# An attention and quantised feed-forward kernel: bf16 parts written once per pair, other owners for the clears, and a new order

### Which function is being tuned?

```python
# x, ctx: (64, 64 channels, 256 positions), f32; 8 heads of 8 dims, softmax over 256 positions
x = x + xattn(layernorm(x), ctx)
x = x + ffn(layernorm(x))          # layernorm over the 256 positions

def xattn(x, c):
    q, k, v = Wq @ x + bq, Wk @ c + bk, Wv @ c + bv     # per batch
    q, k = rope(q, 4), rope(k, 4)                       # first 4 of a head's 8 dims
    p = softmax(q @ k.T / sqrt(8))                      # per head, 256 x 256
    return Wo @ (p @ v) + bo

def ffn(x):                                             # widths 256 -> 1024 -> 256
    inter = silu(mx(x) @ mx4(w_gate).T) * (mx(x) @ mx4(w_up).T)
    return mx(inter) @ mx4(w_down).T                    # mx: blocks of 32, shared power of two
```

### What does the change do?

ScalarE writes each part once, in a buffer of 2 x 3 rows per channel in place of 12, with one instruction for high and one for middle; the DMAs to the scratch write the repeated rows, six per pair in place of four. The scratch is laid out by Q and K. VectorE clears the rows from 96 up of k_stack and of two slots of q_stack ahead of its loop; GpSimd clears the other two slots of q_stack. The ones rows are loaded at step 16 in place of 67, and the first scores wait for them. For batches 4 to 7 a fourth DMA writes zeros over rows 96 to 98 of the q_stack slot. Layernorm subtracts the mean itself, and its negation on VectorE goes. The table of the order is new in nearly every line (306 steps in place of 303); a few of its lines are shown. Matmuls keep 96 and 99 rows.

```diff
-Q_HIGH, Q_MIDDLE = slice(2, 5), slice(1, 6, 4)
-K_HIGH, K_MIDDLE = slice(6, 9), slice(9, 12, 2)
-HIGH, MIDDLE, LOW = slice(2, 7, 4), slice(1, 10, 8), slice(0, 11, 10)
 Q, K = 0, 1
-
-
-ROWS_OF = {Q: (slice(2, 5), slice(1, 6, 4), slice(0, 1)), K: (slice(0, 3), slice(3, 6, 2), slice(4, 5))}
+LOW, MIDDLE, HIGH = range(PARTS)
+
+
+ROWS_OF = {Q: {HIGH: slice(2, 5), MIDDLE: slice(1, 6, 4), LOW: slice(0, 1)},
+           K: {HIGH: slice(0, 3), MIDDLE: slice(4, 6), LOW: slice(3, 4)}}
+
+
+RUNS = {Q: ((0, LOW, 3), (3, HIGH, 2), (5, MIDDLE, 1)), K: ((0, HIGH, 3), (3, LOW, 2), (5, MIDDLE, 1))}
...
-    "parts_out": (60, 91, 126),
+    "parts_out": (60, 95, 128),
-    "stacks": (74, 79, 106, 117, 141, 158),
+    "stacks": (75, 80, 106, 118, 141, 161),
-    "high": (45, 75, 99),
+    "high": (48, 76, 108),
-    "middle": (53, 84, 115),
+    "middle": (54, 91, 119),
-    "normalise_x": (17, 26, 60, 64),
+    "normalise_x": (20, 28, 54, 55),
-    "load_ones": (67,),
+    "load_ones": (16,),
-    "project_first": (16, 18, 20, 24),
+    "project_first": (16, 18, 24, 27),
-    "evacuate_first": (24, 25, 27, 28),
+    "evacuate_first": (18, 21, 30, 31),
-    "clear": (11,),
-    "fill": (5, 7, 8, 10),
+    "fill": (5, 15, 16, 18, 30),
-STEPS = 303
+STEPS = 306
...
-        parts = sb("parts_sb", [P, 2, 2 * PRODUCTS, T], BF16)
+        parts = sb("parts_sb", [P, 2, 2, PARTS, T], BF16)
...
                 sp.wait_ge(s_one, 1)
+                sp.wait_ge(s_kclear, 1)
...
+            def stored(p, w):
+
+                planes = scratch[p - 1].rearrange("r c a t -> (r c a t)").rearrange("(w q c t) -> w q c t", w=2, q=P, t=T)
+                return planes[w]
+
             def parts_out(p):
 
                 wait_parts(sp, p)
-                for tile in range(TILES):
-                    sp.dma_start(scratch[p - 1, :, :, tile, :],
-                                 parts[TILE_ROWS * tile:TILE_ROWS * (tile + 1), p % 2, :, :]
-                                 ).then_inc(s_scr[p - 1], 16)
+                for w in (Q, K):
+                    for row, part, n in RUNS[w]:
+                        if part == HIGH:
+                            src = parts[:, p % 2, w, HIGH:HIGH + 1, :].to_broadcast([P, n, T])
+                        else:
+                            src = parts[:, p % 2, w, part:part + n, :]
+                        sp.dma_start(stored(p, w)[:, row:row + n, :], src).then_inc(s_scr[p - 1], 16)
 
             def load_stack(p, b):
                 n = 2 * p + b
+                slot = n % SLOTS
                 if n < SLOTS:
                     sp.wait_ge(s_clear, 1)
                 else:
+                    sp.wait_ge(s_qclear, 1)
                     sp.wait_ge(s_st, 8 * (n - SLOTS) + 8)
-                sp.wait_ge(s_scr[p - 1], 16 * TILES)
+                    sp.dma_start(q_stack[STACK_ROWS:SHIFT_ROWS, slot], q_stack[SHIFT_ROWS:SHIFT_ROWS + PARTS, slot]
+                                 ).then_inc(s_stk[n - 2], 16)
+                sp.wait_ge(s_scr[p - 1], 16 * 6)
+                own = [stored(p, w).rearrange("(a e) c t -> e c a t", a=TILES) for w in (Q, K)]
                 for hh in range(2):
                     at = 2 * HD * b + HD * hh
-                    sp.dma_start(q_stack[HEAD_ROWS * hh:HEAD_ROWS * (hh + 1), n % SLOTS, hh, :, :],
-                                 scratch[p - 1, at:at + HD, 0:PRODUCTS, :, :]).then_inc(s_stk[n - 2], 16)
-                sp.dma_start(k_stack[0:STACK_ROWS, n % SLOTS, :, :],
-                             scratch[p - 1, 2 * HD * b:2 * HD * (b + 1), PRODUCTS:2 * PRODUCTS, :, :]
-                             ).then_inc(s_stk[n - 2], 16)
+                    sp.dma_start(q_stack[HEAD_ROWS * hh:HEAD_ROWS * (hh + 1), slot, hh, :, :],
+                                 own[Q][at:at + HD]).then_inc(s_stk[n - 2], 16)
+                sp.dma_start(k_stack[0:STACK_ROWS, slot, :, :],
+                             own[K][2 * HD * b:2 * HD * (b + 1)]).then_inc(s_stk[n - 2], 16)
...
+                if n == 0:
+                    pe.wait_ge(s_qclear, 1)
+                    pe.wait_ge(s_ones, 16)
                 if batch < 2 and hh == 0:
                     pe.wait_ge(s_qst, n // 2 + 1)
                     pe.wait_ge(s_kst, n // 2 + 1)
                 elif n % 8 == 0:
-                    pe.wait_ge(s_stk[batch - 2], 48)
+                    pe.wait_ge(s_stk[batch - 2], 48 if batch < SLOTS else 64)
...
-                    pe.wait_ge(s_ones, 16)
...
             def high_part(p):
                 act.wait_ge(s_rope[p], 1)
                 if p == 2:
                     act.wait_ge(s_qsel, 2 * TILES)
                     act.wait_ge(s_ksel, 2 * TILES)
                 elif p > 2:
-                    act.wait_ge(s_scr[p - 3], 16 * TILES)
-                for w, to in ((Q, Q_HIGH), (K, K_HIGH)):
-                    nc.scalar.copy(parts[:, p % 2, to], repeated(qk[:, w, :], 3)).then_inc(s_high, 1)
+                    act.wait_ge(s_scr[p - 3], 16 * 6)
+                nc.scalar.copy(parts[:, p % 2, :, HIGH, :], qk[:, :, :]).then_inc(s_high, 1)
 
             def middle_part(p):
                 act.wait_ge(s_rest[p], 1)
-                for w, to in ((Q, Q_MIDDLE), (K, K_MIDDLE)):
-                    nc.scalar.copy(parts[:, p % 2, to], repeated(qk_rest[:, w, :], 2)).then_inc(s_mid, 1)
+                nc.scalar.copy(parts[:, p % 2, :, MIDDLE, :], qk_rest[:, :, :]).then_inc(s_mid, 1)
...
             def ln1_scales(p):
                 dve.wait_ge(s_mv1, p + 1)
-                nc.vector.tensor_scalar(minus_mean1[:, p, :], mv1[:, p, 0:1], -1.0, None, ALU.mult)
                 nc.vector.tensor_scalar(var1[:, p, :], mv1[:, p, 1:2], EPS, None, ALU.add).then_inc(s_var1, 1)
...
-            def clear_stacks():
-
-                nc.vector.memset(q_stack[:, 2:4, :, :, :].bitcast(I32), 0).then_inc(s_clear, 1)
...
+            nc.vector.memset(k_stack[STACK_ROWS:].bitcast(I32), 0).then_inc(s_kclear, 1)
+            nc.vector.memset(q_stack[STACK_ROWS:, 0:2].bitcast(I32), 0).then_inc(s_qclear, 1)
...
+                elif i < 4:
+                    nc.gpsimd.memset(v_sb[:, i - 2, :, :, :], 1.0).then_inc(s_zero, 1)
                 else:
-                    nc.gpsimd.memset(v_sb[:, i - 2, :, :, :], 1.0).then_inc(s_zero, 1)
+                    nc.gpsimd.memset(q_stack[:, 2:4, :, :, :].bitcast(I32), 0).then_inc(s_clear, 1)
...
-                nc.gpsimd.tensor_scalar(xn[:, p % 2, :], x_in[:, p, :], minus_mean1[:, p, :], rstd1[:, p, :],
-                                        ALU.add, ALU.mult).then_inc(s_xn, 1)
+                nc.gpsimd.tensor_scalar(xn[:, p % 2, :], x_in[:, p, :], mv1[:, p, 0:1], rstd1[:, p, :],
+                                        ALU.subtract, ALU.mult).then_inc(s_xn, 1)
```

More of the change, by code:

```diff
@@ L78 @@
 AT = {
-    "load_weights": (15, 16, 17, 18, 19, 21),
+    "load_weights": (15, 17, 19, 20, 21, 22),
     "load_inputs": (6, 9, 10, 11, 12, 14),
-    "parts_out": (60, 91, 126),
-    "stacks": (74, 79, 106, 117, 141, 158),
-    "load_max": (69, 88, 112, 134, 151, 165, 187, 200),
-    "store": (243, 277, 289, 302),
+    "parts_out": (60, 95, 128),
+    "stacks": (75, 80, 106, 118, 141, 161),
+    "load_max": (71, 90, 115, 139, 150, 168, 192, 210),
+    "store": (249, 285, 295, 305),
     "scores_t": (
[3 rows of a table removed]
[3 rows of a table added]
@@ L89 @@
     ),
     "scores": (
[3 rows of a table removed]
[3 rows of a table added]
     ),
     "pv": (
-        92, 96, 97, 100, 115, 116, 126, 131, 140, 144, 157, 158, 167, 168, 175, 176, 189, 190, 204, 206, 217, 218,
-        226, 227, 231, 232, 239, 240, 255, 256, 258, 259,
-    ),
[L99 to L109, removed]
+        91, 92, 110, 111, 120, 121, 123, 124, 148, 152, 153, 159, 171, 172, 178, 179, 190, 195, 204, 205, 219, 220,
+        226, 227, 233, 234, 241, 245, 252, 257, 260, 261,
+    ),
+    "project_qk": (31, 35, 60, 62, 65, 69),
+    "project_v": (22, 29, 144, 189),
@@ L110 @@
+    "turn_max": (68, 90, 113, 132, 156, 174, 207, 229),
+    "turn_out": (129, 184, 237, 263),
+    "turn_back": (150, 196, 242, 265),
+    "project_out": (161, 214, 248, 267),
+    "turn_xq": (210, 238, 266, 274),
+    "gate_up": (215, 216, 224, 228, 244, 249, 250, 258, 268, 269, 270, 273, 275, 276, 277, 283),
+    "turn_iq": (251, 259, 271, 272, 285, 288, 295, 298),
+    "down": (264, 280, 291, 301),
+    "turn_weights": (128, 135, 192, 201, 255, 262),
     "exp": (
[3 rows of a table removed]
-    ),
-    "evacuate_qk": (30, 33, 65, 68, 70, 91),
@@ L116 @@
-    "high": (45, 75, 99),
-    "middle": (53, 84, 115),
[L118 to L125, removed]
[3 rows of a table added]
+    ),
+    "evacuate_qk": (36, 38, 62, 64, 71, 77),
@@ L126 @@
+    "high": (48, 76, 108),
+    "middle": (54, 91, 119),
+    "evacuate_v": (26, 34, 142, 176),
+    "evacuate_max": (69, 90, 112, 130, 149, 164, 191, 209),
+    "evacuate_o": (115, 124, 152, 168, 195, 208, 225, 241),
+    "evacuate_back": (147, 183, 222, 251),
+    "evacuate_xq": (194, 219, 253, 270),
```

(134 more changed lines are left out.)

### What did one profiled run look like?

One profiled execution on the slowest core, in us unless ns is written; L12 is line 12 of the kernel. 1 busy time (PEld: TensorE's weight loads), 2 busy tenths in 40 slices (PEclk: granted clock), 3 DMA queues, 4 the chain that ended last, 5 costly groups with the idle time before them and its releaser, 6 DMA issues.

```text
span 135.6 us, 2408 instructions; the slowest of 8 cores (134.0 to 135.6 us)
## 1 busy us (share of the span) xinstructions
PE 107.7 (79%) x776; PEld 56.3 (42%) x776; DVE 112.3 (83%) x234; ACT 87.1 (64%) x175; POOL 88.0 (65%) x95
## 2 busy tenths in 40 slices
PE   0099597989689879599999999999989947396352
PEld 0086362657223224145544475443534623142230
DVE  0759986698898999997799999998878867999921
ACT  4156697367597468835998699989799623414130
POOL 7623889446969839999916887496787785066000
PEclk9999965558965899968999999999999999757975
DMA  4799980290433720248040210000000010001011
GB/s 83 196 325 220 260 330 22 51 193 4 135 97 67 171 83 33 60 119 178 4 115 10 79 45 0 4 0 6 5 2 0 0 44 0 0 0 39 0 39 39
DMA packets 11282, 10.36 MB, mean 76 GB/s; under 512 B 1275, under 2 KB 9595, under 8 KB 11271
## 3 DMA queue, kind: packets, MB, share of 16 engines
q1 hardware_dynamic: 11127, 10.22, 28.4%
q10 hardware_dynamic: 144, 0.00, 0.1%
HBM read 7.21 MB, written 2.88 MB: 74 GB/s over the span
## 4 chain that ended last, share of the span: by engine, by line
PE 50%; DVE 21%; ACT 7%; DMA 7%; issue 6%; POOL 5%; SPq 2%; POOLq 0%; DVEq 0%
PE ps L612 10%; PE ps L598 9%; PE ps L583 8%; DVE nm L992 8%; PE ps L734 5%; PE ps L661 4%; DMA c_in<-in_ctx 4%; PE ps L752 3%; DMA k_stack<-parts_scratch 3%; PE ps L703 3%; PE ps L764 2%; ACT probs L808 2%; DVE w_anchor L1158 2%; DVE w_inv L1150 1%; ACT parts_sb L906 1%
## 5 line engine op out<-in xcount | busy, mean ns | idle before, releaser
L992 DVE TENSOR_REDUCE nm<-ps 128x2 f32<-128x512 f32 x64 | 41.3, 683 | 6.3 <-PE ps L583 6.0
L808 ACT ACTIVATE probs<-ps 128x512 f32<-128x512 f32 x64 | 36.0, 605 | 9.2 <-PE ps L598 8.9
L583 PE MATMUL ps<-k_stack,q_stack 96*128 96x256 bf16 x128 | 26.7, 309 | 5.5 <-DVE nm L992 4.8
L598 PE MATMUL ps<-q_stack,k_stack 99*128 99x512 bf16 x64 | 23.5, 406 | 1.5 <-ACT probs L808 1.0
L612 PE MATMUL ps<-probs,v_sb 128*32 128x256 f32 x256 | 19.2, 408 | 0.0
L583 PEld LDWEIGHTS ps<-k_stack,q_stack 96*128 96x128 bf16 x128 | 10.8, 104 | 19.2 <-DVE nm L992 10.4
L1326 POOL TENSOR_TENSOR w_r<-w_raw,w_anchor 128x1024 bf16<-128x1024 f32 x6 | 12.8, 2132 | 3.2 <-DVE w_raw L424 3.2
L1331 POOL TENSOR_TENSOR w_q<-w_r,w_pow 128x1024 bf16<-128x1024 bf16 x6 | 11.8, 1977 | 3.4 <-DVE w_r L1161 3.4
L1317 POOL TENSOR_TENSOR w_raw<-w_raw,w_inv 128x1024 f32<-128x1024 f32 x6 | 12.4, 2073 | 0.5 <-DVE w_inv L1150 0.3
L598 PEld LDWEIGHTS ps<-q_stack,k_stack 99*128 99x128 bf16 x64 | 6.2, 99 | 11.4 <-ACT probs L808 7.2
L447 POOL TENSOR_TENSOR y<-inter,inv 128x512 f32<-128x512 f32 x6 | 6.2, 1047 | 5.0 <-DVE inv L1080 5.0
(11 more groups left out here) (109 smaller groups left out, 225.5 us busy)
## 6 DMA issues: line engine op xcount, KB each, us to landing
parts_scratch<-parts_sb SPq DMA_DIRECT2D x12, 192.0 KB, 3.5
q_stack<-parts_scratch SPq DMA_DIRECT2D x12, 96.0 KB
k_stack<-parts_scratch SPq DMA_DIRECT2D x6, 192.0 KB
w_raw<-in_w_gate SPq DMA_DIRECT2D x2, 512.0 KB, 8.7
w_raw<-in_w_up SPq DMA_DIRECT2D x2, 512.0 KB, 11.2
w_raw<-in_w_down SPq DMA_DIRECT2D x2, 512.0 KB, 11.0
x_in<-in_x SPq DMA_DIRECT2D x4, 128.0 KB, 4.9
c_in<-in_ctx SPq DMA_DIRECT2D x4, 128.0 KB, 4.9
```

Of the source, the lines that this page charges most:

```text
L583: mm = nc.tensor.matmul(ps[:, S_BANK + hh, qt * T:(qt + 1) * T], q_stack[0:STACK_ROWS, slot, hh, tile, qt * P:(qt + 1) * P], k_stack[0:STA ...
L598: nc.tensor.matmul(ps[:, T_BANK + kt, :], k_stack[0:SHIFT_ROWS, slot, tile, kt * P:(kt + 1) * P], q_stack[0:SHIFT_ROWS, slot, :, tile, :], ...
L808: nc.scalar.activation(probs[:, (n // 4) % 2, (n // 2) % 2, n % 2, :], ps[:, T_BANK + n % 2, :], ACT.Exp, scale=HD ** -0.5).then_inc(s_exp, 1)
L992: nc.vector.tensor_reduce(nm[:, b, NM.index("maximum"), at:at + NQ], ps[:, S_BANK + n % 2, :].rearrange("p (q k) -> p q k", q=NQ), AX.X, A ...
```

### What were the times without the change?

| | |
|---|---|
| time, median of 3 runs | 137.58 us (137.37 to 137.71) |
| profiled execution, its own time | 137.4 us |
| its span, slowest of 8 cores | 135.6 us (cores 134.0 to 135.6) |
| busy: PE / VectorE / ScalarE / GpSimd | 107.7 / 112.3 / 87.1 / 88.0 us |
| granted TensorE clock, that core | 0.867 of full speed |
| chain that ended last | PE 50%, DVE 21%, ACT 7%, DMA 7%, issue 6%, POOL 5% |

### What did the forecast say?

No one engine was taken to bound the kernel where the change acts. The sum was 137.6 - 0.95 (casts) + 0.3 (zero rows) - 0.15 (negated mean), or 136.8 us, between 134.9 and 139.2.

### What happened to the run time?

Change in run time: +1.0%.

The changed kernel takes 139.28 us (138.67 to 139.53), the kernel before 137.65 us (137.32 to 138.04): a ratio of 1.0103, with a 95% interval of 1.0067 to 1.0138. By the ratio it is 1.4 us slower. Times here are medians of all runs of a kernel, while every ratio and interval compares only the runs in the faster of two states in which this program is found, so that a ratio can differ from the quotient of two medians.

What follows compares the result with a forecast made beforehand.

Steps and rivals of the forecast that it cites:

- dropping the negated mean saves under 0.2 us in the tail: At the kernel's end, layernorm without the negated mean was to save under 0.2 us; the sum counted 0.15.
- The clears: Near the start: nearly free, as VectorE's 1.76 us fell while inputs came and GpSimd had 2.5 us idle before 14 us.
- The casts: ScalarE's casts of the parts: 1.23 us a pair in place of 2.90, gaining 0.95 us on the chain at 35.44 us.
- The zero rows and the six DMAs per pair: More DMA issues of about 0.7 us; zero rows ahead of the load that landed at 72.75 us were charged 0.3 us.
- 139.5 us as the time if they all fell on a stack that TensorE waits for: Strongest slower way: VectorE absorbs the exponentials' 0.95 us, three issues of 0.7 us delay TensorE; chance of slower overall 0.32.
- a microsecond or two either way: The reordering of the whole loop: said to move the forecast time by this much, with no term in the sum.

### Why was the prediction wrong?

I forecast 136.8 us, between 134.9 and 139.2; measured were 139.28 us against 137.65, just outside the range and on the other side. The main cause is the step that said "dropping the negated mean saves under 0.2 us in the tail". It counted the eight small instructions that VectorE loses and took GpSimd's normalisation to cost the same with a subtraction in it. It doesn't: the 128x256 instruction took 0.55 us adding and 1.22 us subtracting, 0.67 us more, eight times a run, 5.4 us of GpSimd in all. In the changed kernel this form alone accounts for 4.5 us, three times the loss.

- **That this is the cause is shown from both sides.** The kernel before with the subtraction alone took 1.0194 of its time (interval 1.0169 to 1.0220), 2.7 us more. The changed kernel with add in the place of subtract, and nothing else different, took 0.9779 where the changed kernel took 1.0103, so 4.5 us less. It used the same operands, so it is the operation that is slow.
- **Why 5.4 us of one engine are worth 4.5 us of time is known in part.** Four normalisations stand ahead of the attention and four in the chain from a residual to its feed-forward. With add, the median core of the profiled execution had the first score 1.0 us earlier, the first exponential 1.4 us and the first residual 4.0 us earlier (65.0 us in place of 69.0). From the last residual to the last output it took 21.1 us in place of 22.0. In the middle TensorE's granted clock tells the cores apart. In the changed kernel five cores had a mean of 0.79 of full speed between 48 and 56 us and reached the first residual at 68.4 to 70.5 us; the three that kept 2.4 GHz there reached it at 65.9 to 66.9. With add one core had such a fall (67.1 us), and the seven others were at 64.2 to 65.3. So among cores without that fall the word is worth 1.2 us at the first residual and 2.8 at the last output, by their medians, and the rest goes with the clock. How often cores fall differs between executions, so the shares of the first and the second layernorm stay open: either one put back alone gave 3.0 and 3.9 us, each to about 1.2 us either way, which is more than both together.
- **The clears were not nearly free.** I looked for idle time of GpSimd and found it; I didn't ask what VectorE would be doing. VectorE's cast of Q, 0.29 us before, took 0.91 to 1.30 us beside GpSimd's clear. The Trainium skill, "SBUF — State Buffer", section "Who interferes with whom", states such a lock between VectorE's casts and GpSimd, and the trace agrees. With that clear back on VectorE the cast took 0.29 us again and the kernel 1.0024 of the time of before, about 1.1 us less than the changed kernel, though the two intervals touch (0.9981 to 1.0067 and 1.0067 to 1.0138). The two causes aren't apart: with add the clear started about 1 us earlier and the cast took 0.61 us on most cores, so the 4.5 us hold a part of this 1.1. VectorE's own two clears, 1.76 us each, cost nothing that shows. They held its first statistics back from 3.33 us to 5.15, but GpSimd, which waits for these, began its first reciprocal root at 6.19 us in place of 6.39.
- **The casts were sized right.** I said 1.23 us a pair and 0.95 us of gain on the chain. They took 0.62 us each and 5.0 us less in all, of which 2.9 us show in ScalarE's busy time, since records of neighbouring instructions overlap. The 1.56 us that they held of the chain became 0.52.
- **The zero rows and the six DMAs per pair didn't show.** I charged 0.3 us and named 139.5 us as the time if they all fell on a stack that TensorE waits for. The time came close to that, but not by that way: after its start TensorE waited for no DMA at all in the changed kernel, where it had waited 0.2 us before, and the writes to the scratch landed 2.2 us after their issue, not 3.5. Neither was taken out by itself.
- **The order was left at "a microsecond or two either way".** The new order in the kernel before took 0.9890 of its time, 1.5 us faster. Two of its five runs were slower than before's median and aren't in that ratio; with them the median gains 1.2 us. The changed kernel with add goes 1.1 points below that, 0.9779 against 0.9890; this is a difference of two runs, and it holds the single casts, the clears, the DMAs and the dropped negations together.

So the change held some 3 us of gain with add in place, about half of it from the order and the rest not taken apart, and one slow instruction form that took 4.5 us.

### What carries over to other kernels?

An instruction that is "the same but for the operation" took twice as long on GpSimd here: time the form before counting what it saves elsewhere. Here eight negations of 0.15 us on VectorE bought eight normalisations that were 0.67 us shorter. When work moves to GpSimd, look at what VectorE does in that stretch, not only at where GpSimd is idle. When cores with the same instructions end microseconds apart, lay their granted clocks side by side before explaining the mean.

### What did the runs show of the hardware?

- GpSimd's two-step tensor_scalar over 128x256 f32 took 0.55 us as add, multiply and 1.22 us as subtract, multiply, with the same operands: 0.67 us more for 256 elements of a partition, or 2.6 ns each at this one size.
- VectorE was held by GpSimd in an instruction with two SBUF inputs too. In the changed kernel its 128x1024 f32 addition took 2.82 us where three others of its line took 1.21 to 1.22 (the other two 2.26 and 1.50); GpSimd was reading the weights from 27.06 to 29.15 us. Timelines of VectorE, then GpSimd:

```profile
27.41 2.82 DVE L425 TENSOR_TENSOR w_raw<-w_raw,w_anchor 128x1024 f32<-128x1024 f32 x1
...
27.06 2.09 POOL L1324 TENSOR_TENSOR w_raw<-w_raw,w_inv 128x1024 f32<-128x1024 f32 x1
```

  The same section of the Trainium skill's "SBUF — State Buffer" says that two SBUF inputs contend with a GpSimd instruction that reads SBUF; 29.15 plus 1.21 is 30.36, and the addition ended at 30.23.
- Cores that run the same instructions in one execution were granted different clocks. From 48 to 56 us it was 0.79 of full speed on five cores of the changed kernel and 1.00 on three, and the five reached the first residual 1.5 to 4.6 us later than the three (68.4 to 70.5 us, and 65.9 to 66.9). A core that was slowed from 36 to 48 us instead (0.72) was 0.8 to 1.0 us behind the two that were slowed in neither stretch (66.9 us, and 65.9 and 66.1).
